# Query maxima from matmuls on 32-row groups in place of masked 128-row matmuls

### What does this kernel compute?

```python
q = (jnp.einsum('bld,ed->ble', inp1, Wq) + bq).reshape(b, l1, HEAD_N, QK_HEAD)
k = (jnp.einsum('bmd,ed->bme', inp2, Wk) + bk).reshape(b, l2, HEAD_N, QK_HEAD)
v = (jnp.einsum('bmd,ed->bme', inp2, Wv) + bv).reshape(b, l2, HEAD_N, V_HEAD)
s = jax.nn.softmax(jnp.einsum('blhd,bmhd->blmh', q, k) * SCALE, axis=2)
res = jnp.einsum('blmh,bmhd->blhd', s, v)
denom = jnp.sqrt(jnp.sum(s * s, axis=2))[..., None]
res = res / denom
...
G, idx = jax.lax.top_k(scores.T, k)
X_in = xt[idx]
h = jax.nn.gelu(jnp.einsum('ekd,edh->ekh', X_in, W1) + b1[:, None, :], approximate=False)
X_e = jnp.einsum('ekh,ehd->ekd', h, W2) + b2[:, None, :]
```

### What was edited?

Each group of maxima scores is now one matmul over 32 rows, that is two heads, with 32 rows of the queries as weights and 308 columns of keys (two copies, each with one of the two heads' rows zeroed). There are four such row groups in a tile, so a chunk has 32 groups in place of 24. The key copies per batch fall from eight to two. The groups are dealt over slots 2 to 7 as 5, 6, 5, 6, 5, 5 in place of four in each. VectorE reduces two heads at a time in place of three or two.

```diff
-MAX_GROUPS = [(0, 3), (3, 3), (6, 2)]
+ROW_GROUPS = P // 32
+MAX_FROM = [0, 5, 11, 16, 22, 27, 32]
...
-        kbd = sb("kbd", [P, KD, HPT, L2], f32r, att)
+        kbd = sb("kbd", [P, KD, 2, L2], f32r, att)
...
-            GROUPS = [(t, et, j, n) for t in range(TPC) for et in range(KD) for j, n in MAX_GROUPS]
+            GROUPS = [(t, et, g) for t in range(TPC) for et in range(KD) for g in range(ROW_GROUPS)]
 
             def scores_for_maxima(first, end, banks=MAXB):
                 for k in range(first, end):
-                    t, et, j, n = GROUPS[k]
+                    t, et, g = GROUPS[k]
+                    rows = slice(32 * g, 32 * g + 32)
...
-                    pe.matmul(banks[k % len(banks)][:, 0:n * L2], qhi[:, et, t * P:(t + 1) * P],
-                              kbd[:, et, j:j + n, :].rearrange("p j n -> p (j n)"),
+                    pe.matmul(banks[k % len(banks)][:, 0:2 * L2], qhi[rows, et, t * P:(t + 1) * P],
+                              kbd[rows, et, :, :].rearrange("p j n -> p (j n)"),
                               start=True, stop=True).then_inc(max_full, 1)
...
-                    k = 4 * (slot - 2) if has["prepare"] and 2 <= slot < 8 else None
+                    k = end = None
+                    if has["prepare"] and 2 <= slot < 8:
+                        k, end = MAX_FROM[slot - 2:slot]
                     scores(quad, 2 * r, parity)
                     if k is not None:
                         scores_for_maxima(k, k + 1)
...
-                        scores_for_maxima(k + 3, k + 4)
+                        scores_for_maxima(k + 3, end)
...
-                for j in range(HPT):
-                    last = dve.tensor_scalar(kbd[:, :, j, :], khi[:, :, :].bitcast(f32),
-                                             cf[:, C_HEAD + j:C_HEAD + j + 1], None, ALU.mult)
+                for s in range(2):
+                    last = dve.tensor_scalar(kbd[:, :, s, :], khi[:, :, :].bitcast(f32),
+                                             cf[:, C_HALF + s:C_HALF + s + 1], None, ALU.mult)
...
-                        for j, n in MAX_GROUPS:
+                        for g in range(ROW_GROUPS):
                             tally.next(max_full)
-                            dve.tensor_reduce(maxes[:, t, et * HPT + j:et * HPT + j + n],
-                                              banks[k % len(banks)][:, 0:n * L2]
+                            first = et * HPT + 2 * g
+                            dve.tensor_reduce(maxes[:, t, first:first + 2],
+                                              banks[k % len(banks)][:, 0:2 * L2]
                                               .rearrange("p (j n) -> p j n", n=L2), AX, ALU.max)\
                                .then_inc(max_free, 1)
```

More of the change, by code:

```diff
@@ L395, in build_kernel @@
             **{s: 16 * 6 for s in ks_in}, v_staged: 1, v_ready: 1, qhi_ready: 4, qlo_ready: 4,
-            q_stacked: 2 * 16 * 12, max_full: 48, max_free: 48, negmax_ready: 2,
+            q_stacked: 2 * 16 * 12, max_full: 64, max_free: 64, negmax_ready: 2,
             negmaxT_ready: 2, m_stacked[0]: 32, m_stacked[1]: 32, score_full: 48, exp_done: 48, sq_done: 32,
```

### What did one profiled run look like?

The page is one execution under the profiler, slowest core; times in us unless marked ns, Lnnn a source line. Parts: engine busy times, 40 slices in busy tenths (PEclk is TensorE's granted clock), DMA queues, the critical chain, the costliest instruction groups (busy, mean ns, idle before and its releaser), DMA issues.

```text
span 847.7 us, 13806 instructions
## 1 busy us (share of the span) xinstructions
PE 705.3 (83%) x4446; PEld 505.8 (60%) x4446; DVE 633.3 (75%) x1392; ACT 350.1 (41%) x661; POOL 390.6 (46%) x399
## 2 busy tenths in 40 slices
PE   4799889789978989430118999999999999999997
PEld 3344344334443533230016897979889797988987
DVE  4868888888988873579856869596786959778572
ACT  2256646455635556242304435152432515244340
POOL 1145545454545576110052472827447282845515
PEclk9699999899989999755558999999999999999999
DMA  6554462447253530330110362525436242533404
GB/s 164 136 127 105 114 173 79 119 106 193 70 134 78 146 85 16 124 105 0 50 37 14 100 105 64 80 64 119 86 99 103 71 75 61 122 83 99 56 8 44
DMA packets 58693, 76.55 MB, mean 90 GB/s; under 512 B 7168, under 2 KB 46208, under 8 KB 58624
## 3 DMA queue, kind: packets, MB, share of 16 engines
q1 hardware_dynamic: 46368, 59.30, 25.8%
q0 software_dynamic: 12288, 16.79, 11.9%
HBM read 37.79 MB, written 16.78 MB: 64 GB/s over the span
## 4 chain that ended last, share of the span: by engine, by line
PE 68%; DVE 22%; issue 3%; POOL 3%; DMA 2%; ACT 1%; SPq 0%; DVEq 0%; POOLq 0%; ACTq 0%
PE bank L1100 22%; PE bank L1084 22%; PE bank L867 5%; PE bank L886 3%; PE bank L900 3%; DVE above L1394 3%; PE bank L851 3%; PE bank L904 2%; DVE xn L1143 2%; DVE maxes L1215 2%; PE bank L909 2%; PE bank L838 2%; PE bank L1067 2%; PE bank L924 2%; DVE bn L1132 2%
## 5 line engine op out<-in xcount | busy, mean ns | idle before, releaser
L1100 PE MATMUL bank<-w2s,hid 128*128 128x256 f32 x1536 | 193.1, 285 | 3.9 <-issue 3.9
L1100 PEld LDWEIGHTS bank<-w2s,hid 128*128 128x128 f32 x1536 | 186.4, 191 | 7.2 <-issue 6.8
L1084 PE MATMUL bank<-xt,w1s 128*128 128x512 f32 x768 | 188.7, 400 | 0.0
L1624 POOL TENSOR_TENSOR sq<-ex 128x512 f32<-128x512 f32 x128 | 137.7, 1091 | 104.6 <-ACT ex L643 104.5
L1084 PEld LDWEIGHTS bank<-xt,w1s 128*128 128x128 f32 x768 | 142.5, 189 | 32.1
L788 ACT ACTIVATE hact<-bank,b1c 128x512 f32<-128x512 f32 x128 | 88.1, 688 | 107.9 <-DVE hid L1565 55.2
L1215 DVE TENSOR_REDUCE maxes<-bank 128x3 f32<-128x462 f32 (+1 forms) x192 | 102.0, 578 | 27.4 <-PE bank L867 26.9
L1694 POOL TENSOR_TENSOR carrier<-carrier 128x1 f32<-128x1 f32 x72 | 35.9, 498 | 159.6 <-DVE tok_next L1526 118.3
L1714 POOL DMA_INDIRECT out_dram<-y,tok_now x64 | 99.9, 1561 | 13.8 <-issue 11.2
L1565 DVE TENSOR_TENSOR hid<-hact,hid 128x512 fp32r<-128x512 f32 x128 | 94.4, 737 | 1.2
L643 ACT ACTIVATE ex<-bank 128x512 f32<-128x512 f32 x128 | 72.7, 592 | 45.7 <-PE bank L886 45.2
(11 more groups left out here) (174 smaller groups left out, 928.4 us busy)
## 6 DMA issues: line engine op xcount, KB each, us to landing
qs<-qhi SPq DMA_DIRECT2D x64, 128.0 KB, 2.4
w1raw<-w_dram SPq DMA_DIRECT2D x8, 1024.0 KB, 8.1
w2raw<-w_dram SPq DMA_DIRECT2D x8, 1024.0 KB, 5.3
ks<-kst SPq DMA_DIRECT2D x96, 48.0 KB, 1.9
xc<-x_dram SPq DMA_DIRECT2D x8, 512.0 KB, 4.3
qs<-qlo SPq DMA_DIRECT2D x32, 128.0 KB, 2.4
xr<-x_dram SPq DMA_DIRECT2D x8, 512.0 KB, 3.9
out_dram<-x SPq DMA_DIRECT2D x8, 512.0 KB, 4.8
```

The lines of the kernel that those rows point to most:

```text
L1084: last = pe.matmul(HIDB[k % 4][:, :], w1s[a][:, at:at + P], xt[b][:, d, h * CT:(h + 1) * CT], start=(i == 0 and d == 0), stop=(i == 2 and ...
L1100: last = pe.matmul(YB[n % 2][:, 0:D], hid[a][:, m, n * P:(n + 1) * P], w2s[b][:, m * D:(m + 1) * D], start=(m == 0 and i == 0), stop=(m == ...
L1624: pool.tensor_tensor(sq[:, (quad % 2) * 4 + 2 * i + part, :], e, e, ALU.mult)\
```

### How fast was the old version?

| what | value |
|---|---|
| median of three runs | 850.86 us (849.82 to 850.94) |
| the profiled execution, span | 847.7 us |
| TensorE busy | 705.3 us (83%) |
| VectorE busy | 633.3 us (75%) |
| maxima matmuls (L867), 192 | 72.3 us busy |
| maxima reductions (L1215), 192 | 102.0 us busy |
| chain of waits, share by engine | PE 68%, DVE 22% |

### What was predicted before the run?

The prediction took TensorE to bound slots 2 to 7 at about 2.87 us each and VectorE the stretches between chunks' maxima. It summed 850.9 + 21 (shape switches) - 6 (key copies) = 866 us, range 842 to 880.

### Faster or slower?

Slower: a run takes 3.9% more time than it did.

The changed kernel takes 882.81 us (median of four runs, 880.62 to 885.53) against 850.34 us before, measured beside it: a ratio of 1.0388, 95% interval 1.0366 to 1.041, about 32 us slower. The profiled execution has a span of 883.7 us against 847.7 us.

The account below looks back on a forecast made before the run.

Parts of the forecast that it names:

- The clock was left at what it was before: Whole kernel: the sum 850.9 + 21 - 6 us has no term for a change of TensorE's clock.
- No more columns are streamed, the cost is in the order of shapes, 0.4 to 0.7 us a slot: Slots 2 to 7: columns unchanged, four more shape switches a slot, net 0.4 to 0.7 us, 17 to 29 us in all.
- side-by-side streaming: Inside a burst of two or three, row groups may stream together, giving back about 0.3 us a slot.
- the 0.24 us ahead of the weighted sums: Price of one shape switch, from 0.28 against 0.52 us before the 32-column weighted sums; assumed the same for row groups.
- changing the tiling mode drains TensorE: Skill statement cited for the switch price on TensorE; the gap before the weighted sums was said to agree.
- The reductions cost 1.2 us more a chunk on VectorE, hidden in the slower slots; 1 us in all.: VectorE's maxima reductions: 1.2 us more a chunk, hidden in slower slots, costing 1 us in the first, VectorE-bound preparation.
- Six fewer key copies give 6 us back.: VectorE's chain between chunks' maxima: six fewer masked copies save 1.8 of 2.38 us a batch, about 6 us over four.

### Why was the prediction wrong?

The forecast was 866 us in a range of 842 to 880; the kernel took 882.8. Slower was right, the amount was not. In what follows a maxima phase is the stretch in which the next chunk's maxima are computed, six slots long; there are seven in attention, with gaps between them in which VectorE prepares a chunk. Times of phases and gaps are from the profiled execution of each kernel.

**The main cause** is the shape of the 32-row matmuls, alternating with full-array ones. With all 128 rows put back, and with them the eight key copies, and the rest of the new grouping left, the kernel took 861.15 us, 21.7 less than the changed kernel. With 64-row groups and the same eight copies it took 886.1, so the shape without the copies costs 25 us. In the profiled executions the shape adds 29.7 us to the seven maxima phases (157.7 against 128.0 us), of two kinds.

- *Weight loads laid open, about 14 us.* A load of 0.18 us into a row group starts only when the full-array matmul before it has streamed, and so does the one of 0.19 us on the way back. In the four phases at full clock the shape costs 2.0 to 2.1 us each, or 0.34 us in each of six slots; over seven phases 14 us. With the single matmul of a slot moved into a burst, which takes out one way in and one way out a slot, the 32-row kernel gained 26 us and the 128-row kernel 0.9. Of the 26 us some 17 are 2.4 us in each of seven phases, as measured at full clock; the rest is clock.
- *Half clock inside the phases, about 15 us.* The other three phases took 21.5 us more than with 128 rows, 15.4 beyond 2.0 each. Most of it lies in the first (granted clock 0.55, 26.39 us, against 1.00 and 16.23) and the fourth (0.68, 26.88 us, against 0.91 and 19.04). The first was at 0.54 in the traces of the kernels with 64-row groups and with fewer bursts as well, and at 1.00 in every traced kernel with 128 rows. So row groups bring it on, but not always: with fewer bursts only the slowest of five executions was traced (863.11 us, mean clock 0.896), and the other four (855.44 to 857.27 us, 0.907 to 0.909) had a mean clock close to that of the 128-row kernel (0.908 to 0.912). That, and the unchanged 0.54 with 64 rows in use, point to the breaks around the row groups more than to the rows in use; no run has the one without the other, and the cause of the low clock stays open.

Point by point:

- *The clock was left at what it was before.* This is the step that failed: the sum had no term for it, and it is about 15 us. The trace of before had a hint: the fourth phase already ran at a granted clock of 0.84.
- *"No more columns are streamed, the cost is in the order of shapes, 0.4 to 0.7 us a slot", 21 us in the sum.* In size close, in part by luck. At full clock a slot of the changed kernel took 0.47 us more than before, 20 us over 42 slots: 0.34 us for the shape, net of the side-by-side streaming, and the rest for the new grouping. (The sum itself took 21 us, where the middle of 17 to 29 and 1 us of reductions come to 24.) A burst of two or three takes the 0.34 us of one, which was forecast as possible. But the price was read off the wrong gap: the 0.24 us ahead of the weighted sums was put down to their 32 columns of output, and tiny matmuls of 32 columns in place of 128 cost nothing (868.88 against 868.26 us). The weighted sums are also float32 where the tiny ones are float32r, and longer; what their gap is stays open. What costs is going between 128 rows and fewer, in either direction.
- *The Trainium skill, page "TensorEngine Tiling (Array Packing)", section "Key Properties": changing the tiling mode drains TensorE.* The trace agrees for row tiling (0.43 us behind a full-array matmul in place of 0.23) and not for the tiny narrow matmuls, whose hand-over stayed at 0.23; there the measurement decides.
- *"The reductions cost 1.2 us more a chunk on VectorE, hidden in the slower slots; 1 us in all."* Undersized. With 128 rows the new grouping, which includes eight key copies as before, cost 12 us. In spans that is 5.4 in the phases, where a burst of three fills all three banks and the next matmul waits for VectorE, and 5.7 in the gaps. Of these 4.5 are one small VectorE step that went from 225 to 892 ns on average: it lasts until 0.08 us after a square on GpSimd whenever that square has begun first, and 0.23 us otherwise, and the new grouping shifted it by about 0.25 us, from just ahead of the square to just behind its start. The changed kernel has it too (836 ns). That the two costs of the grouping simply add to that of the shape was not shown.
- *"Six fewer key copies give 6 us back."* Oversized. The copies went from 2.38 to 0.64 us in most batches, but the gaps of the changed kernel are only 3.5 us shorter than those of the kernel with 128 rows and eight copies (145.2 against 148.7); the kernel with 64-row groups and eight copies has 148.9.

Against the kernel before, the profiled span grew by 36.0 us (847.7 to 883.7): 19.9 for seven phases at 2.84 us each as at full clock, 15.2 beyond that in the three phases with a low clock, 2.2 in the gaps where 6 less was forecast, 0.9 ahead of the first gap, and 2.1 less after the last phase. These are parts of one span, so that they add up is no test of their causes. The forecast missed the clock, 15 us, and the gaps, 8 us.

### What carries over to other kernels?

Matmuls on part of the rows stream side by side, but each change between them and full-array matmuls lays a weight load open. As single matmuls between others they lost here. In bursts of three they broke even at full clock: 18.34 us a phase against 18.43 with 128 rows in the same order. Look at the granted clock stretch by stretch, not on average, when a change alters what TensorE does: half of the shape's cost here was clock. Look also at the time and mean clock of the executions that were not traced: one trace can show the rare one. When the work is cut into more, smaller pieces, count the bursts against the buffers, even where the totals of both engines leave room.

### What did the runs show that I had not expected?

A burst of three 32-row matmuls took no longer than one, 0.34 us. The Trainium skill, page "TensorE: Matmul & The Clock Gate", section "Part 3: Packing small matmuls — row/col tiling", says that matmuls in distinct row groups run at the same time; the trace agrees.

Row groups of 64 and of 32 cost the same at full clock, 19.75 and 19.74 us in the second phase. And the kernel with row groups and one burst fewer (856.66 us) came out 3.6 us ahead of the one with full rows in the same order (860.26 us). Their phases at full clock are equal to 0.1 us, so the lead is no gain of the row groups' matmuls; it is about what the six saved key copies are worth (3.5 us).

A small VectorE step that starts 0.02 to 0.17 us after a GpSimd square lasted until the square was done, 0.94 to 1.10 us in place of 0.23, in all 44 cases of eight traces.
